# Expert keys stacked by halves, in 24 transfers instead of 12

**Trace summary.** The page is one execution under the profiler, slowest core; times in us unless marked ns, Lnnn a source line. Parts: engine busy times, 40 slices in busy tenths (PEclk is TensorE's granted clock), DMA queues, the critical chain, the costliest instruction groups (busy, mean ns, idle before and its releaser), DMA issues. The chain is left out here.

```text
span 2604.1 us, 35226 instructions
## 1 busy us (share of the span) xinstructions
PE 2071.2 (80%) x12042; PEld 1346.2 (52%) x12043; DVE 1162.7 (45%) x2086; ACT 764.4 (29%) x1438; POOL 583.4 (22%) x584
## 2 busy tenths in 40 slices
PE   7996763388979979989987987888798888782868
PEld 4543333145555745655565665555556556561653
DVE  4435673244355344443635334363455244325553
ACT  1212210032344244323433332243343332230302
POOL 0000302112133133312323222132233122125000
PEclk9996885687999989889989887799898887776889
DMA  7000001323320302233230223323103404433000
GB/s 307 1 0 28 0 5 38 101 58 76 80 70 10 80 27 62 66 76 70 73 76 26 53 75 80 85 57 76 27 13 72 118 14 98 92 76 94 5 10 32
DMA packets 79765, 156.80 MB, mean 60 GB/s; under 512 B 17216, under 2 KB 52832, under 8 KB 70880
## 3 DMA queue, kind: packets, MB, share of 16 engines
q1 hardware_dynamic: 76384, 144.86, 21.9%
q0 software_dynamic: 3072, 8.39, 1.0%
HBM read 51.75 MB, written 29.10 MB: 31 GB/s over the span
## 5 line engine op out<-in xcount | busy, mean ns | idle before, releaser
L1334 DVE TENSOR_REDUCE moe_mx<-moe_banks 128x1 f32<-128x1024 f32 x348 | 416.0, 1219 | 384.7 <-PE moe_banks L1556 356.8
L1466 ACT ACTIVATE moe_prob<-moe_banks 128x512 f32<-128x512 f32 (+1 forms) x736 | 374.4, 531 | 360.2 <-PE moe_banks L1579 344.3
L1556 PE MATMUL moe_banks<-moe_ks,moe_qs 96*128 96x512 f32 x696 | 302.2, 522 | 114.5 <-DMA moe_qs<-moe_qlo 94.2
L1579 PE MATMUL moe_banks<-moe_qs,moe_ks 98*128 98x256 f32 (+1 forms) x1472 | 338.6, 336 | 64.1 <-ACT moe_prob L1466 38.9
L1579 PEld LDWEIGHTS moe_banks<-moe_qs,moe_ks 98*128 98x128 f32 x1472 | 263.4, 220 | 199.9 <-ACT moe_prob L1466 100.6
L1267 POOL TENSOR_TENSOR moe_acc<-moe_prob 128x512 f32<-128x512 f32 (+1 forms) x184 | 202.8, 1125 | 622.5 <-ACT moe_prob L1466 622.5
L1556 PEld LDWEIGHTS moe_banks<-moe_ks,moe_qs 96*128 96x128 f32 x696 | 133.0, 222 | 212.1 <-DMA moe_qs<-moe_qlo 87.9
L1589 PE MATMUL moe_banks<-moe_prob,moe_val 128*32 128x256 f32 (+1 forms) x2944 | 236.3, 398 | 1.2
L1714 PE MATMUL moe_banks<-experts_xt,moe_wkv 128*128 128x512 f32 x272 | 133.9, 628 | 66.0 <-DMA moe_bv<-in_moe_bv 66.0
L1525 PE MATMUL moe_banks<-moe_w,moe_ht 128*128 128x256 f32 x624 | 177.7, 417 | 0.0
L1363 DVE SCALAR_TENSOR_TENSOR moe_klo<-moe_banks,moe_bk,moe_khi 128x512 fp32r<-128x512 f32 x68 | 51.0, 751 | 259.9 <-ACT moe_khi L1472 259.5
(11 more groups left out here) (369 smaller groups left out, 2600.6 us busy)
## 6 DMA issues: line engine op xcount, KB each, us to landing
moe_ks<-moe_khi SPq DMA_DIRECT2D x136, 256.0 KB, 5.0
moe_ks<-moe_klo SPq DMA_DIRECT2D x68, 256.0 KB, 5.0
slots<-early_zeros SPq DMA_DIRECT2D x16, 1024.0 KB, 24.9
moe_w<-in_moe_w SPq DMA_DIRECT2D x16, 1024.0 KB, 6.2
moe_qs<-moe_qhi SPq DMA_DIRECT2D x192, 64.0 KB, 2.0
moe_xq<-slots SPq DMA_DIRECT2D x24, 256.0 KB, 2.8
moe_qs<-moe_qlo SPq DMA_DIRECT2D x96, 64.0 KB, 2.0
slots<-moe_x SPq DMA_DIRECT2D x23, 256.0 KB, 2.2
```

The lines of the kernel that those rows point to most:

```text
L1334: v.tensor_reduce(mx[:, h % 2, t:t + 1], ps[:, 2 * t:2 * t + 2, :].rearrange("p a n -> p (a n)"), AX, ALU.max)\
L1466: a.activation(prob[:, i % 2, x, :, 0:w * P], ps[:, 4 + x % 2, :].rearrange("p (c n) -> p c n", n=QB)[:, :, 0:w * P], ACT.Exp, scale=SCALE ...
L1556: mm = pe.matmul(ps[:, 2 * t + a, :], qs[0:KR, j % 2, h, t * P:(t + 1) * P], ks[0:KR, h, a * BANK:(a + 1) * BANK], start=True, stop=True)
L1579: mm = pe.matmul(ps[:, 4 + x % 2, c * QB:c * QB + w * P], ks[:, HG * g + x, (2 * i + c) * P:(2 * i + c + 1) * P], qs[:, j % 2, HG * g + x, ...
```

**Timings so far.**

| what | value |
|---|---|
| median of 3 runs | 2610.51 us (2603.51 to 2624.81) |
| profiled execution | 2605.87 us, span 2604.1 us |
| PE busy | 2071.2 us (80%) |
| DVE busy | 1162.7 us (45%) |
| ACT busy | 764.4 us (29%) |
| POOL busy | 583.4 us (22%) |
| granted TensorE clock, mean | 0.854 |
| first scores (L1556), idle before, ended by the DMA of moe_qs | 94.2 us |

**Computes.**

```python
def _expert(x, Wqkv, bqkv, Wo, bo, g1, be1, W1, bf1, W2, bf2, g2, be2):
    qkv = x @ Wqkv.T + bqkv
    q, k, v = jnp.split(qkv, 3, axis=-1)
    q, k, v = (to_heads(q), to_heads(k), to_heads(v))
    attn = jax.nn.softmax(jnp.einsum('bhqd,bhkd->bhqk', q * scale, k), axis=-1)
    ctx = jnp.einsum('bhqk,bhkd->bhqd', attn, v).transpose(0, 2, 1, 3).reshape(b, s, d)
    x = _layernorm(x + ctx @ Wo.T + bo, g1, be1)
    h = jax.nn.gelu(x @ W1.T + bf1, approximate=False)
    h = jax.nn.gelu(h @ W2.T + bf2, approximate=False)
    return _layernorm(x + h, g2, be2)
...
eo = jax.vmap(_expert, in_axes=(None,) + (0,) * 12)(x, Wqkv, bqkv, Wo, bo, g1, be1, W1, bf1, W2, bf2, g2, be2)
return jnp.einsum('ebsd,bse->bsd', eo, gated)
```

**Patch.** The keys are made with the halves of the positions in the outer loop and the two blocks of channels in the inner one: both blocks of positions 0 to 511 first, then both of 512 to 1023. The stack of each half is issued by itself, twelve transfers of 128 KB, after a wait for that half's khi alone; the wait for its klo stands before the ninth. The order of the transfers is a table K_ORDER of (part of the stack, group of source partitions). A row of a transfer, 8 KB in one piece before, becomes two pieces of 2 KB. The semaphore that TensorE waits on counts 24 transfers.

```diff
@@ -1097,7 +1097,9 @@
         KU = CC * HALVES
         VU = TPB // 2
         SCALE = float(DH) ** -0.5
-        STACK = 3 * H // 2 * 16
+        STACK, STACK_K = 3 * H // 2 * 16, HALVES * 3 * H // 2 * 16
+        K_ORDER = ((0, 0), (2, 2), (0, 1), (2, 3), (0, 2), (2, 0), (0, 3), (2, 1), (1, 0), (1, 2), (1, 1), (1, 3))
+        K_HIGH = 2 * H // 2
         CP = TPB // 2
         MT = HG // 2
         ST = MT + CP * HG
@@ -1157,11 +1159,14 @@
                             .then_inc(qs_in[2 * a // HG], 16)
 
             def stack_k(seg):
-                hold(sp, khi_ready, (seg + 1) * KU, held_sp)
-                hold(sp, klo_ready, (seg + 1) * KU, held_sp)
-                for a in range(H // 2):
-                    for k, part in enumerate((khi, klo, khi)):
-                        sp.dma_start(ks[DH * k:DH * (k + 1), 2 * a:2 * a + 2].bitcast(F32), part[DH * a:DH * (a + 1)].bitcast(F32))\
+                for half in range(HALVES):
+                    keys = slice(half * BANK, (half + 1) * BANK)
+                    hold(sp, khi_ready, seg * KU + CC * (half + 1), held_sp)
+                    for k, a in K_ORDER:
+                        if (k, a) == K_ORDER[K_HIGH]:
+                            hold(sp, klo_ready, seg * KU + CC * (half + 1), held_sp)
+                        part = klo if k == 1 else khi
+                        sp.dma_start(ks[DH * k:DH * (k + 1), 2 * a:2 * a + 2, keys].bitcast(F32), part[DH * a:DH * (a + 1), :, keys].bitcast(F32))\
                             .then_inc(ks_in, 16)
 
             def write_rows(row, slot):
@@ -1357,7 +1362,7 @@
                     v.bn_aggr(mv1[:, j % 2, t], bn1[:, j % 2, t]).then_inc(mv1_ready, QT // w)
 
             def keep_k_low(seg, i):
-                k, h = i // HALVES, i % HALVES
+                h, k = i // CC, i % CC
                 v.wait_ge(khi_ready, seg * KU + i + 1)
                 half = slice(h * BANK, (h + 1) * BANK)
                 v.scalar_tensor_tensor(out=klo[:, k, half], in0=ps[:, i, :], scalar=bk[:, k:k + 1], in1=khi[:, k, half].bitcast(F32),
@@ -1709,7 +1714,7 @@
                 if b == 0:
                     pe.wait_ge(wkv_in, 48 * (e + 1))
                 for i in range(KU):
-                    o, h = i // HALVES, i % HALVES
+                    h, o = i // CC, i % CC
                     for k in range(CC):
                         mm = pe.matmul(ps[:, i, :], wkv[:, k, o * P:(o + 1) * P], xt[:, k, b * N + h * BANK:b * N + (h + 1) * BANK],
                                        start=(k == 0), stop=(k == CC - 1))
@@ -1746,7 +1751,7 @@
 
                     def waits_first():
                         pe.wait_ge(qlo_ready, CC * (s + 1))
-                        pe.wait_ge(ks_in, (seg + 1) * STACK)
+                        pe.wait_ge(ks_in, (seg + 1) * STACK_K)
                         pe.wait_ge(qs_in[0], (s + 1) * STACK // G)
                         first()
```

**Predicted.** TensorE was taken to stop at each hand-over for queries issued behind the key stack; 17 stops shortened by 3.8 us each, about 65 us, with the work behind moving forward, gave 2548 us, range 2530 to 2592.

**Effect.** Faster: a run takes 2.7% less time than it did.

| what | before | after |
|---|---|---|
| median of 4 runs each | 2616.03 us | 2545.46 us (2542.21 to 2560.2) |
| profiled execution: time, span | 2605.87, 2604.1 us | 2542.22, 2540.5 us |
| PE busy | 2071.2 us | 2061.2 us |
| granted TensorE clock, mean | 0.854 | 0.860 |
| first scores, idle until the DMA of moe_qs | 94.2 us, 17 times | 39.1 us, 12 times |

The ratio is 0.9734, with a 95% interval of 0.969 to 0.9778: faster by 2.7%, some 71 us.

The account below looks back on a forecast made before the run.

Parts of the forecast that it names:

- the term for the stops: TensorE's 17 stops at the first scores, mean 5.5 us: 3.8 us saved each, about 65 us in all.
- What bounds the hand-over: Between segments TensorE waits for queries queued behind the key stack, 94.2 us over 17; stack starts about 5.5 us earlier.
- The length of the stack: SyncE's queue: 24 half-size key transfers take about 15 us, moving the bytes about 14; stack ends some 4.5 us earlier.
- The way to the other side: Key stack: 2 KB pieces slow transfers to 1.1 us, stack 26 us, about 2730 us; slower by over 1%: 0.06.
- The alternating order: Order of the key stack's transfers: possible help against the doubtful smaller packets; no size given.

**Why the prediction was right in sum, and where its terms were off.**

The forecast was 2548 us, with 2530 to 2592; measured were 2545.46 us, 71 us less than before. The closeness is in part luck: the term for the stops was 10 us too large, and a saving beyond the stops, which the sum did not have, stood beside it. (The forecast's own sum, 2610.5 less 65, makes 2545.5 and not 2548; that is of no weight.)

**What bounds the hand-over: right in the main.** The claim was that TensorE stops at the first scores of each segment because the stacked queries are issued behind the stacked keys, so that the end of the key stack sets the stop. The main cause of the gain is that the stack now starts 5.5 us earlier, as forecast (3.5 us instead of 9.0 after the first upper key part is begun, mean of 17 hand-overs), as it waits for two blocks of upper keys and not for all four. It is shown by taking this away: with all else changed but the stack held until all keys were made, the kernel took 2647.77 us instead of 2545.46, and TensorE's stops came to 115.8 us instead of 39.1. The kernel before had 94.2. The claim was not complete. In eight of the 17 hand-overs three loads for the next expert also stand ahead of the queries (3.2 us before, 2.1 after the change), and whether the queries would do better ahead of these loads was not tried.

**The length of the stack: mis-sized.** The step was that 24 transfers take about 15 us, about as long as the twelve did, so that the stack ends 4.5 us earlier. The issues came 0.66 us apart, 15.8 us in the hand-over from which the forecast was worked out (the third) and 16.2 in the mean of all, where twelve took 13.6. In six hand-overs a single issue took 1.3 to 2.0 us instead of 0.6; what held it is open. So of the 5.5 us gained at the start 2.6 were lost again, and the end moved by 2.9 us in the mean. The six query transfers that the first scores need landed 3.5 us earlier in the mean, in part because the loads between stack and queries took the queue 1.1 us less in the eight hand-overs that have them.

**The stops: right in direction, a little too large.** Forecast were 3.8 us saved at each stop, 65 us in all; the profile shows 3.2 us, 55.1 in all. In the third hand-over the stop of 3.31 us vanished as forecast, and four others of 2.7 to 3.2 us did too. The long stops were to shrink by 4.5 us. Five of 5.1 to 6.8 us shrank by 3.5 to 4.8, as 6.78 to 1.98, but five others of over 6 us by only 2.2 to 3.2: among them 12.79 to 10.59, 8.20 to 4.99, 6.23 to 3.95.

**What the sum left out: the clock.** Before the change TensorE ran the matmuls behind every one of the 17 stops largely at the lower clock, 1.2 instead of 2.4 GHz: its grant was 0.50 to 0.67 in the four microseconds from the first scores on. After it ten of the 17 hand-overs ran on at 1.00. The two groups of matmuls there took 28.2 us less, 451.7 instead of 479.9, and the other kernels bear it out: 450.4 with the early start and the plain order, 480.7 and 483.4 in two kernels whose stops came to 94.2 and 115.8 us. Other groups took more, and TensorE's busy time as a whole fell by 10.0 us; 55.1 + 10.0 makes 65.1, against 63.6 by which the span fell. How much of the 10.0 is due to the change can't be told, since that total differed by 11.6 us between two kernels with equal stops. A second sign that stops cost more than their length comes from the medians. In the four kernels whose stops changed, the median moved by 1.3 to 1.5 times as much as the stops did (71 us for 55.1, 77 for 55.6, 33 for 21.6, 35 for 23.5), with the stops read in one execution each. That the clock is the whole of this surplus is not shown.

**The way to the other side: did not come.** The forecast's strongest way to a slower kernel was that pieces of 2 KB slow a transfer to 1.1 us. The median issue of 128 KB took 0.60 us, as long as one of 64 KB, and landed after 2.4 us.

**The alternating order: of no weight in this change.** The twelve transfers of a half are issued with lower and upper partitions in turn, and the forecast left open whether that helps. With the transfers of each half in plain order the kernel took 2538.42 us, the stack had the same length, and the stops were 38.6 us. The order does matter to the twelve whole transfers: there, by itself, it shortened the stack from 13.6 to 10.6 us and brought the kernel from 2615.0 to 2579.93 us, though the last key landed 16.8 us after the first issue, hardly sooner than before (17.1). The likeliest reading, argued and not shown by itself, is that small transfers are spaced by their issue, 0.66 us each, which the DMA engines keep up with in any order, while large ones are issued faster than they are moved and held the queue at 1.25 us each, which the alternating order eases without moving the bytes faster.

**What to carry to other kernels.**

Where an engine stops for a transfer, look at what stands ahead of that transfer in its queue and at what the first of those waits for: here a wait for two of four blocks of keys instead of all of them was worth the whole gain, while splitting the transfers without the earlier start made the kernel slower by 1.3%. Splitting has a price in issues: 24 small ones held the queue for 16.2 us where twelve large ones had held it for 13.6. It pays when it buys more time at the start than it costs at the end. And a stop of TensorE can cost more than its length: behind all 17 stops of 2.7 to 12.8 us the grant was 0.50 to 0.67, while behind five of 0.2 to 2.0 us in the changed kernel it stayed at 1.00.

**What had not been expected of the hardware.**

- Twelve transfers of 256 KB with the same bytes and pieces hold the queue 13.6 or 10.6 us, by their order alone, while the last of them lands 17.1 or 16.8 us after the first issue.
- A queue that is released sooner is not the same as data that land sooner: with that order the six query transfers behind landed 4.9 us after their issue in the mean instead of 2.4, and of 3.0 us gained in issuing only 1.4 us reached TensorE.
- Pieces of 2 KB, 64 to a transfer, kept up with the issues in the third hand-over: 128 KB every 0.66 us, about 199 GB/s; the whole transfers with pieces of 8 KB had gone at 256 KB every 1.14 us, about 230 GB/s.
- The same loads of weights take the queue longer behind large transfers: 0.99 and 0.93 us for the first two behind whole key transfers, 0.40 and 0.36 us behind halves.
